# First block's attention heads: six of ten score rows built by ScalarE's relu and an adding DMA that reads its row from memory for every partition

### What is the reference?

```python
def _gat_layer(x, src, dst, W, a_src, a_dst, b, heads, d_out, concat):
    N = x.shape[0]
    h = (x @ W).reshape(N, heads, d_out)
    as_n = jnp.einsum('nhd,hd->nh', h, a_src)
    ad_n = jnp.einsum('nhd,hd->nh', h, a_dst)
    e = jax.nn.leaky_relu(as_n[src] + ad_n[dst], NEG_SLOPE)      # slope 0.2
    e_max = jax.lax.stop_gradient(jax.ops.segment_max(e, dst, num_segments=N))
    ex = jnp.exp(e - e_max[dst])
    denom = jax.ops.segment_sum(ex, dst, num_segments=N)
    alpha = ex / (denom[dst] + 1e-16)
    msg = alpha[:, :, None] * h[src]
    out = jax.ops.segment_sum(msg, dst, num_segments=N)
    out = out.reshape(N, heads * d_out) if concat else out.mean(axis=1)
    return out + b

# two blocks, each: x = layernorm(x + gat(elu(gat(x, heads, concat)), 1 head))
# N = 1250 nodes of 768 features, 20000 edges and the loops
# block 0: 8 heads of 96, then 1 of 768; block 1: 4 heads of 512, then 1 of 768
```

### What was edited?

In each of the first seven heads, tiles 0, 1, 2, 7, 8 and 9 (in the last head tiles 7, 8 and 9) are no longer built by VectorE's `sub`. With `max(a, b) = relu(a - b) + b`, ScalarE writes `relu(0.8 (ad + as))` into one of three slots, from a broadcast row `ad_b`, and a DMA issued by GpSimd with `accum_op=add` adds the second row of `p_rows` to the slot, read from memory once for each of the 125 partitions (in head 0 from `p_b`). The exponential then works in the slot in place. The raw destination scores get a broadcast load of their own for each head (`ad_rows`), and the head's loads are spelled for 128 partitions in place of 125. The row's sums are now turned and spread by TensorE before the head's matmuls, and the ELU steps stand elsewhere between the tiles. Buffers are joined into `pool_buf` to make room for the slots. In the diff, lines of "..." leave out hunks.

```diff
@@ -45,6 +45,7 @@
     as_rows = nc.dram_tensor("as_rows", (GH, N), F32, kind="Internal").ap()
+    ad_rows = nc.dram_tensor("ad_rows", (HA, N), F32, kind="Internal").ap()
     p_rows = nc.dram_tensor("p_rows", (GH, 2, N), F32, kind="Internal").ap()
...
@@ -69,10 +70,12 @@
         areg = sb("areg", [128, T * N], F32)
         ring = sb("ring", [128, 4, N], F32)
         p_b = sb("p_b", [128, 2, N], F32)
-        wbuf = sb("wbuf", [128, KF * 2 * CB], F16)
-        stage = sb("stage", [128, 2, 512], F32)
-        arow1 = sb("arow1", [128, 2, CB], F32)
-        xt = sb("xt", [128, 2, 2, KF, P], F16)
+        W_AT = KF * CB
+        pool_buf = sb("pool_buf", [128, W_AT + 2 * 512 + 2 * CB + 2 * KF * P], F32)
+        wbuf = pool_buf[:, 0:W_AT].bitcast(F16)
+        stage = pool_buf[:, W_AT:W_AT + 1024].rearrange("p (a n) -> p a n", a=2)
+        arow1 = pool_buf[:, W_AT + 1024:W_AT + 1024 + 2 * CB].rearrange("p (a n) -> p a n", a=2)
+        xt = pool_buf[:, W_AT + 1024 + 2 * CB:].bitcast(F16).rearrange("p (a l k n) -> p a l k n", a=2, l=2, k=KF)
         zb = sb("zb", [128, N], F32)
         hl_out = sb("hl_out", [128, 2, N], F16)
         ident = sb("ident", [128, 128], F32)
...
@@ -141,13 +144,15 @@
         W1B_AT = 2 * T * N - KF * 2 * CB
         w1b = [(a16[:, W1B_AT:] if k == 1 else wbuf[:, :]).rearrange("p (k l n) -> p k l n", k=KF, l=2)
                for k in range(HB)]
-        wf = wbuf[:, :].bitcast(F32)
+        wf = pool_buf[:, 0:W_AT]
         arow = wf[:, 0:2 * F].rearrange("p (a n) -> p a n", a=2)
         p_lin = p_b[:, :, :].rearrange("p a n -> p (a n)")
         xin = p_lin[:, 0:2 * F].rearrange("p (a n) -> p a n", a=2)
         b2_b = p_lin[:, 2 * F:3 * F]
         as_0 = wf[:, 2 * F:2 * F + N]
+        ad_b = wf[:, 0:N]
+        r_slot = [pool_buf[:, at:at + N] for at in range(2 * F + N, 2 * F + 4 * N, N)]
         as_b = ring[:, 2, :]
         as_z = zb
...
@@ -338,6 +347,23 @@
             return g - (g >= G0) - (g >= G1) - (g >= G2)
+        SUMMED = [[0, 1, 2, 7, 8, 9]] * (HA - 1) + [[7, 8, 9]]
+        TAKEN = [[t for t in range(T) if t not in tiles] for tiles in SUMMED]
+        TAKEN_AT = [{0: (3,), 2: (4,), 4: (5,), 5: (6,)}] * (HA - 1) + [{0: (0, 1), 1: (2,), 2: (3,), 3: (4,), 4: (5,), 5: (6,)}]
+
+        def subs(g):
+
+            return sum(len(tiles) for tiles in TAKEN[:g]) + T * max(g - HA, 0)
+
+        def relus(g):
+
...
@@ -457,6 +483,12 @@
                 pool.wait_ge(xt_ready, t - 1)
                 pool.dma_start(xin0[0:P, t % 2, :], x[t * P:(t + 1) * P, :]).then_inc(x_in[t % 2], 16)
+            for g in range(HA):
+                pool.wait_ge(*(spread_used_v, spreads(0, 6) // 2) if g == 0 else (m_stored, 16 * rows(g)))
+                for n in range(relus(g), relus(g + 1)):
+                    pool.wait_ge(relu_done, n + 1)
+                    pool.dma_start(r_slot[n % 3][0:P], p_rows[g, 1].partition_broadcast(P) if g else p_b[0:P, 1, :], accum_op=ALU.add).then_inc(add_done[n % 3], 16)
+
             arows(1, arow, as2_0.rearrange("h c -> (h c)"), ad2_0.rearrange("h c -> (h c)"), (arow_used, 1))
             jobs_stored(pool)
...
@@ -531,12 +563,20 @@
                              row_out[0:n * T, 0, :]).then_inc(row_stored, 16)
                 sp.wait_ge(row_stored, 16 * (nth + 1))
+            def load_ad(g):
+
+                if g == 0:
+                    sp.wait_ge(ad_stored, 16)
+                else:
+                    sp.wait_ge(relu_done, relus(g))
+                sp.dma_start(ad_b[:, :], ad_rows[g].partition_broadcast(128)).then_inc(ad_in, 16)
+
             def load_as(g):
...
@@ -546,8 +586,9 @@
                     before_load()
                 sp.wait_ge(m_stored, 16 * rows(g))
                 if g >= 1:
-                    sp.wait_ge(sub_done, T * g)
-                sp.dma_start(p_b[0:P], p_rows[g].partition_broadcast(P)).then_inc(pb_in, 16)
+                    sp.wait_ge(sub_done, subs(g))
+                    added(sp, 1)
+                sp.dma_start(p_b[:, :, :], p_rows[g].partition_broadcast(128)).then_inc(pb_in, 16)
             def store_h1(n, scratch, width, chunk):
...
@@ -614,10 +655,18 @@
             for b in range(T):
                 job_io(BATCH[b])
             store_rows(0, HA, 0)
+            sp.dma_start(ad_rows.rearrange("h (t p) -> (h t) p", p=P), row_out[0:HA * T, 1, :]).then_inc(ad_stored, 16)
             load_as(1)
+            load_ad(0)
+
+            def load_scores(g):
+                if g + 1 < HA:
+                    load_as(g + 1)
+                load_ad(g)
+
             for g in range(HA + 1):
                 if g + 1 < HA:
-                    row_of_m(g + 1, lambda: load_as(g + 2) if g + 2 < HA else None)
+                    row_of_m(g + 1, lambda: load_scores(g + 1))
                 if g == HA:
                     sp.wait_ge(a_used, T * HA)
...
@@ -845,13 +903,17 @@
             pe.wait_ge(al_done, 1)
             spread_row(al_src[0:P, 0, :], (0, 1, 2), PIECES)
-            turn_scores(0, HA, 7)
+            turn_both_scores(HA, 7)
             pe.wait_ge(m_done, 1)
             pe.wait_ge(spread_used, spreads(0, 3))
             spread_row(pcol[0:P, 0, :], (3, 4, 5), PIECES)
             spread_row(pcol[0:P, 1, :], (0, 1, 2), PIECES)
             pe.wait_ge(spread_used_v, spreads(0, 6) // 2)
             for g in range(HA):
+                if 1 <= g < HA - 1:
+                    turn_z(g - 1, CA)
+                    for q in range(3):
+                        spread_z(g - 1, q)
                 if g + 1 < HA:
                     turn_m(g + 1)
                 aggregate_0(g)
...
@@ -1232,30 +1294,80 @@
                     nc.scalar.activation(row[0:P, c:c + w], PS[0:P, bank, 0:w], ACT.Copy).then_inc(spread_used, 1)
             row_out_of(0, 0, as_z[:, :], PIECES, (0, 1, 2))
-            scores_out(HA, 0, 7)
+            act.wait_ge(alt_done, 1)
+            nc.scalar.activation(row_out[0:HA * T, :, :].rearrange("p a n -> p (a n)"), PS[0:HA * T, 7, 0:2 * P],
+                                 ACT.Copy).then_inc(alt_used, 1)
             row_out_of(0, 3, p_b[:, 0, :], PIECES, (3, 4, 5))
-            for g in range(HA + 1):
-                if g + 1 < HA:
-                    m_out(g + 1)
-
-                def activate(t):
...
-                    if t == 9:
-                        elu_relu(g - 1, CA, g - 1, 2)
-                    if t == 10:
-                        elu_high(g - 1, CA, 2)
-
-                if g < HA:
-                    weights_of(g, activate if g >= 1 else None)
-                else:
-                    for t in range(T + LAG):
-                        activate(t)
+            def weights_of_head(g):
+
+                def relu(r):
+                    n = relus(g) + r
+                    t = SUMMED[g][r]
+                    if r == 0:
+                        act.wait_ge(ad_in, 16 * (g + 1))
+                    if r >= 3:
+                        act.wait_ge(mul_done, g * T + SUMMED[g][r - 3] + 1)
+                    elif g >= 1:
+                        act.wait_ge(mul_done, (g - 1) * T + SUMMED[g - 1][r + 3] + 1)
+                    nc.scalar.activation(r_slot[n % 3][0:P], ad_b[0:P], ACT.Relu, scale=1 - SLOPE,
+                                         bias=al_rest[0:P, g % 2, t:t + 1]).then_inc(relu_done, 1)
+
+                def exp(t):
+                    if t in SUMMED[g]:
+                        n = relus(g) + SUMMED[g].index(t)
+                        x_ = r_slot[n % 3][0:P]
+                        act.wait_ge(add_done[n % 3], 16 * (n // 3 + 1))
+                    else:
+                        n = TAKEN[g].index(t)
+                        x_ = ring[0:P, n % 2, :]
+                        act.wait_ge(sub_done, subs(g) + n + 1)
+                    nc.scalar.activation(x_, x_, ACT.Exp, bias=al_low[0:P, g % 2, t:t + 1]).then_inc(exp_done, 1)
+
+                for r in range(3):
+                    relu(r)
+                if g == HA - 1:
+                    for t in range(T):
+                        exp(t)
+                        last_steps(g, t)
+                    return
+                if g >= 1:
+                    act.wait_ge(a_used, T * g)
+                    sums_out(slice(CA, CA + 1), 3 * ((g - 1) % 2))
+                    z_out(g - 1, CA, range(3))
+                for t in range(3):
+                    exp(t)
+                m_out(g + 1)
+                exp(3)
+                relu(3)
+                relu(4)
+                exp(4)
+                relu(5)
+                if g >= 1:
+                    elu_exp(g - 1, CA, g - 1, 2)
+                    elu_relu(g - 1, CA, g - 1, 2)
+                for t in range(5, 8):
+                    exp(t)
+                if g >= 1:
+                    elu_high(g - 1, CA, 2)
+                exp(8)
+                exp(9)
+
+            def last_steps(g, t):
+                if t == 0:
+                    act.wait_ge(a_used, T * g)
```

(160 more changed lines are left out.)

### Where does the old version spend its time?

How to read it: one execution, slowest core, us unless ns; L and a number is a source line. 1 busy time by engine, 2 the same in 40 slices (tenths; PEclk the granted TensorE clock), 3 DMA queues, 4 the chain that set the end, 5 groups by cost and what they waited for, 6 DMA issues and landing times.

```text
span 1759.2 us, 21038 instructions
## 1 busy us (share of the span) xinstructions
PE 1442.5 (82%) x7669; PEld 991.4 (56%) x7669; DVE 1234.5 (70%) x1809; ACT 571.7 (33%) x731; POOL 85.3 (5%) x154
## 2 busy tenths in 40 slices
PE   6889855655567769959889989899998798999797
PEld 3566643323234437847767645555554356887686
DVE  7788868999999975888545736874965731114884
ACT  3245412244444441133113423533634531000410
POOL 6000000000000000000000100000000001000010
PEclk9999977777887788979899999899999899999799
DMA  3245210111111034412332323456335355110032
GB/s 102 53 120 192 93 34 15 43 54 54 44 50 53 13 99 123 127 36 68 126 115 81 93 90 75 98 125 106 83 56 108 69 57 205 62 62 21 1 110 75
DMA packets 96213, 140.30 MB, mean 80 GB/s; under 512 B 53759, under 2 KB 70967, under 8 KB 93663
## 3 DMA queue, kind: packets, MB, share of 16 engines
q1 hardware_dynamic: 85424, 80.72, 18.6%
q0 software_dynamic: 10704, 58.42, 10.9%
HBM read 100.65 MB, written 38.46 MB: 79 GB/s over the span
## 4 chain that ended last, share of the span: by engine, by line
PE 51%; DVE 28%; issue 7%; DMA 7%; ACT 5%; DVEq 1%; POOL 0%; ACTq 0%; SPq 0%; POOLq 0%
PE PS L719 14%; PE PS L908 9%; DVE ring L1489 7%; PE PS L722 7%; PE PS L987 5%; PE PS L818 5%; DVE ring L1540 4%; DMA h1s<-hl_out 4%; PE PS L760 4%; DVE areg L1555 3%; DVE ring L1555 3%; PE PS L791 2%; DVE areg L1562 1%; DVE hl_out L1598 1%; PE PS L842 1%
## 5 line engine op out<-in xcount | busy, mean ns | idle before, releaser
L987 PE MATMUL PS<-areg,hreg 125*128 125x375 f16 (+1 forms) x1440 | 267.1, 343 | 9.2 <-DVE wbuf L1583 7.5
L818 PE MATMUL PS<-areg,hreg 125*128 125x375 f32 (+1 forms) x480 | 206.0, 580 | 52.0 <-DVE areg L1555 51.9
L1153 ACT ACTIVATE ring<-ring,al_low 125x1250 f32<-125x1250 f32 x140 | 187.1, 1336 | 171.9 <-DVE ring L1540 169.8
L908 PE MATMUL PS<-hreg,areg 125*125 125x385 f16 (+1 forms) x1200 | 210.3, 336 | 13.9 <-ACT areg L1161 13.0
L1540 DVE SCALAR_TENSOR_TENSOR ring<-p_b,al_rest 125x1250 f32<-125x1250 f32 x140 | 210.9, 1514 | 7.5 <-DMA p_b<-p_rows 5.1
L987 PEld LDWEIGHTS PS<-areg,hreg 125*128 125x128 f16 x1440 | 141.4, 99 | 127.2 <-DVE wbuf L1583 8.2
L908 PEld LDWEIGHTS PS<-hreg,areg 125*125 125x125 f16 x1200 | 166.6, 140 | 56.1 <-issue 13.3
L818 PEld LDWEIGHTS PS<-areg,hreg 125*128 125x128 f32 x480 | 97.9, 213 | 141.0 <-issue 86.8
L1643 DVE CUSTOM_DVE_ANT_0 wbuf<-PS,wbuf 125x768 bf16<-125x768 f32 x40 | 36.7, 954 | 136.2 <-ACT hreg L1264 116.5
L760 PE MATMUL PS<-areg 128*125 x528 | 110.0, 352 | 17.4 <-issue 9.8
L719 PE MATMUL PS<-wbuf,xt 128*125 128x512 f16 x360 | 116.5, 394 | 7.1 <-DVE hreg L1718 5.6
(11 more groups left out here) (207 smaller groups left out, 2055.4 us busy)
## 6 DMA issues: line engine op xcount, KB each, us to landing
xt<-x1t POOLq DMA_DIRECT2D x38, 375.0 KB, 3.3
hreg<-in_L_gnn_W SPq DMA_DIRECT2D x48, 256.0 KB, 5.1
p_b<-p_rows SPq DMA_DIRECT2D x10, 1220.7 KB
h1s<-hl_out SPq DMA_DIRECT2D x28, 312.5 KB, 7.2
ring<-h1s POOLq DMA_DIRECT2D x10, 875.0 KB, 4.9
stage<-in_L_gnn_W SPq DMA_DIRECT2D x32, 192.0 KB, 4.9
w2b_s<-arow SPq DMA_DIRECT2D x32, 192.0 KB, 6.2
wbuf<-w1b_s POOLq DMA_DIRECT2D x3, 1536.0 KB, 6.8
```

Source lines behind the costliest of these rows:

```text
L818: last = nc.tensor.matmul(PS[:, bank + q, 0:w], h0[0:P, t, g, :], a32[0:P, t, c:c + w], start=t == 0, stop=t == T - 1)
L908: last = nc.tensor.matmul(PS[0:P, b + i, 0:w], ahl[0:P, la, t, d * P:(d + 1) * P], hl2[0:P, lh, t, c:c + w], start=begin and la + lh == 0, ...
L987: last = nc.tensor.matmul(PS[:, bank + q, 0:w], lhs, ahl[0:P, l, t, c:c + w], start=t == 0 and i == 0, stop=t == T - 1 and i == len(terms) ...
L1153: nc.scalar.activation(ring[0:P, j % 2, :], ring[0:P, j % 2, :], ACT.Exp, bias=al_low[0:P, g % 2, t:t + 1]).then_inc(exp_done, 1)
```

### How fast was the old version?

| | |
|---|---|
| median of 3 runs | 1765.36 us (1762.77 to 1772.41) |
| the profiled execution's own time | 1761.07 us |
| its span in the profile | 1759.2 us |
| TensorE matmuls busy | 1442.5 us (82%) |
| VectorE busy | 1234.5 us (70%) |
| ScalarE busy | 571.7 us (33%) |
| GpSimd busy | 85.3 us (5%) |
| share of the chain that ended last | PE 51%, DVE 28%, DMA 7% |

### What happened to the run time?

New time over old: 0.9703, so faster.

The changed kernel takes 1713.54 us (median of 4 runs, 1711.47 to 1717.04) against 1765.09 us: a ratio of 0.9703, with an interval of 0.967 to 0.9736, or 52 us less. The profiled execution took 1717.04 us with a span of 1715.2 us, against 1761.07 and 1759.2 us before.

The account below looks back on a forecast made before the run. It took VectorE to bound the first block's heads, busy 49.51 of 50 us: 68 us saved less 17 us of stall leaves 51 us of gain; with 2 us for longer set-up, 1716 us, range 1690 to 1772 us.

Parts of the forecast that it names:

- The main cause: In the first block's heads VectorE sets the pace; taking 45 score rows of 1.514 us from it saves 68 us.
- ScalarE and TensorE have room: In the first block's heads ScalarE gains about 8 us a head, staying near 30 of 43 us; TensorE has room too.
- An adding transfer takes 11.5 us, and the last of a head stalls VectorE for 2 to 3 us, 17 us in all: In seven heads the last three transfers, estimated at 11.5 us, are wanted some 10 us after issue: 17 us of stall.
- Adding moves twice the bytes, which was the reason for 11.5 us: In GpSimd's transfers the add must also read its target, so 11.5 us where a plain transfer would take 6.7.
- GpSimd's transfers seem to use few engines: GpSimd's 375 KB transfers land in 4.8 us for 125 partitions against 3.3 for 128, so they seem to use few engines.
- The rest costs 2 us for a longer set-up: Outside the score rows and stalls, the change was to add 2 us for a longer set-up.
- Slower if a transfer takes over 19 us: Above about 19 us per adding transfer, stall eats the 9.1 us saved in a head; slower was given 0.20.

### Why was the prediction right, and where its terms were off?

The prediction was 1716 us, and 1713.5 us was measured. The main cause is the one forecast: within the first block's heads VectorE set the pace, busy 49.5 of 50 us, and the change takes 45 score rows of 1.51 us from it. With all else of the change kept and these rows put back on VectorE the kernel took 1746.4 us, and its heads ended at 665.9 us of the profile; with the rows gone and the adding transfers left out it took 1679.4 us, and they ended at 599.9. That is 66 us in the heads and 67 us by the ratios, where 68 were forecast.

- *ScalarE and TensorE have room.* Right. With 45 relus more ScalarE is busy 27.3 of 50 us and TensorE 36.4. With the adding transfers left out nothing else took their place: VectorE's wait before the multiplications fell from 39.9 to 6.6 us.
- *An adding transfer takes 11.5 us, and the last of a head stalls VectorE for 2 to 3 us, 17 us in all.* This term was half of what it should have been. The last transfer took 14.4 to 14.9 us in five heads of six and VectorE waited 39.9 us in all, about 5 us a head; the heads end 35.4 us later with the transfers than without (27 us by the ratios). What the forecast left out is the company: the next head's 1250 KB broadcast, and two stores behind it, go out while the last adding transfers are under way, on transfer engines that are already full. With these held back until the adding transfers had landed, the last one took 11.0 to 11.5 us, the heads ended 24.3 us earlier, and the kernel took 1689.9 us (ratio 0.9619 in place of 0.9703).
- *Adding moves twice the bytes, which was the reason for 11.5 us.* Half true. With the row from on-chip memory, as in head 0, adding costs nearly that: 6.9 us for a copy in the same place, 12.9 for an add. With the row from memory the median is 8.4 us against 9.4, and the full engines moved 230 GB/s against 203. But the last transfer of a head, the one that VectorE waits for, landed within 9.3 us as a copy and took 14.9 as an add, and so the kernel with copies took 1678.3 us, as little as with no transfers.
- *GpSimd's transfers seem to use few engines.* This was wrong for the adding transfers. The broadcasts to 125 partitions kept the transfer engines at a share of 0.32, but three adding transfers in flight filled them (share 1.02). How many one of them uses was not isolated.
- *The rest costs 2 us for a longer set-up.* It gained instead. The maxima of the second head begin at 270.6 us against 271.1 before, so the set-up did not grow, and with the score rows still on VectorE the rest of the change ends the heads 8.4 us earlier (12 us of the whole kernel by the ratio). Of these 8.4 us, 6 to 7 come with the new order of the ELU steps and of TensorE's sums (between 300 and 600 us of the profile VectorE no longer waits 3.3 us for exponentials and 3.2 for sums), and 1.4 to 2.2 with loads spelled for 128 partitions in place of 125. These loads alone made the kernel before 0.55% faster (1756.6 us), most of which the profile does not place. I had read from the rows that 125 partitions use a third of the transfer engines and did not carry it over to the loads that the change widens. The Trainium skill, "DMA: Bandwidth & Descriptors", section "Why a DMA increments its semaphore by 16 and not by 1", states how many of the 16 engines a transfer is spread over: the largest number up to 16 that divides its slowest dimension, which is 5 for 125 partitions and 16 for 128. The traces agree: a share of 0.32 is 5 of 16, and the broadcast went from 12.0 to 5.7 us.
- So the total was right partly by luck, because errors met. In the heads, 8.4 us were gained that the sum did not have and 18 us more were lost to the transfers: 66.0 - 35.4 + 8.4 = 39.0 us, 10 less than the 49 forecast. The other 12.5 us of the 51.6 measured lie outside the heads, where the change does next to nothing: 5.0 us behind them in the two profiled executions, the rest in how far these lie from their medians. Behind the heads the variants of this kernel spread over 10 us whatever their edit, so what gave these 12.5 us stays open.
- *Slower if a transfer takes over 19 us.* It did not come to that. The nearest case was the run whose adds read their row from on-chip memory: the last of a head took 17.3 to 18.3 us, and the kernel was still 1.9% faster than before.

### What carries over to other kernels?

Work taken from the engine that sets the pace comes back whole only if what replaces it lands in time, so time the last piece of each round in the chain of waits and not the median of its kind, and ask what else is put on the same transfer engines in that stretch. Here one wait that kept a 1250 KB broadcast and two stores behind the urgent 610 KB transfers gave back another 0.8%. Where a tile has 125 partitions and its buffer has 128, spell broadcasts for 128: here it halved the time of one (12.0 to 5.7 us). And judge an edit to one stage by where that stage ends in the trace: here that set the wide loads (1.4 to 2.2 us) apart from the new order (6 to 7 us), which the ratios could not.

### What did the runs show of the hardware?

- With the transfer engines full, a mix of broadcasts and adds moved 290 GB/s, plain copies issued by GpSimd 230 from memory and 227 from on-chip memory, adds from memory 203 and adds from on-chip memory 147 to 150. That a source in memory is the faster one for an add I had not expected. The Trainium skill, "DMA: Bandwidth & Descriptors", section "SDMA does more than copy", names an inline unit in the transfer engine for such sums. No run here shows where the sum is made.
- GpSimd is busy longer with the issue of an adding transfer than of a copy (0.83 against 0.52 us). The timeline of GpSimd in the changed kernel and in the one with copies (start us, us, ...):
```profile
468.98 0.83 POOL L490 DMA_DIRECT2D pool_buf<-p_rows  x1 [1.62 <-ACT pool_buf L1312]
```
```profile
451.84 0.52 POOL L490 DMA_DIRECT2D pool_buf<-p_rows  x1 [1.93 <-ACT pool_buf L1312]
```
